# Softmax of a windowed attention stack: scaling, subtraction and sums on VectorE, or sixteen exponentials with row sums on ScalarE

**Profiler page.** How to read it: one execution, slowest core, us unless ns; L and a number is a source line. 1 busy time by engine, 2 the same in 40 slices (tenths; PEclk the granted TensorE clock), 3 DMA queues, 4 the chain that set the end, 5 groups by cost and what they waited for, 6 DMA issues and landing times.

```text
span 6056.7 us, 163278 instructions
## 1 busy us (share of the span) xinstructions
PE 4590.5 (76%) x63963; PEld 2760.8 (46%) x63995; DVE 4637.2 (77%) x9748; ACT 2338.1 (39%) x4021; POOL 1723.4 (28%) x1461
## 2 busy tenths in 40 slices
PE   4555787888878888888655546878888887878887
PEld 1222355555555555555411113555555554555554
DVE  3444788888888888888645456888888888888886
ACT  1221344444444444444222213444444444444443
POOL 1000233333333333333200002333333333333332
PEclk6666899999999999999866667999999999999999
DMA  2111001101111010110111110011010110100100
GB/s 64 17 17 17 15 26 33 36 24 40 30 33 33 26 41 26 35 34 23 38 15 20 16 20 21 24 34 37 24 41 27 34 37 23 41 27 25 34 24 23
DMA packets 144574, 174.60 MB, mean 29 GB/s; under 512 B 40323, under 2 KB 90367, under 8 KB 142303
## 3 DMA queue, kind: packets, MB, share of 16 engines
q1 hardware_dynamic: 143838, 163.88, 11.0%
HBM read 54.35 MB, written 8.78 MB: 10 GB/s over the span
## 4 chain that ended last, share of the span: by engine, by line
DVE 54%; PE 19%; issue 17%; DMA 4%; ACT 4%; SPq 1%; DVEq 1%; ACTq 0%
DVE ROTB L598 6%; DVE ROTB L592 5%; DVE QN L633 5%; DVE SA L300 4%; DVE SS L586 4%; DVE MXS L617 4%; DVE SMS L638 4%; DVE PB L621 3%; PE M L751 2%; DVE ON L658 2%; PE S L892 2%; PE R L774 2%; DVE SA L311 2%; DVE SY L314 2%; DVE SA L309 2%
## 5 line engine op out<-in xcount | busy, mean ns | idle before, releaser
L1199 POOL TENSOR_TENSOR QN<-ROTB 128x512 f32<-128x512 f32 x768 | 975.8, 1271 | 2431.8 <-DVE ROTB L598 2387.7
L847 PE MATMUL R<-W,XS 128*128 (+1 forms) x1536 | 798.2, 636 | 44.9 <-issue 24.8
L1081 ACT ACTIVATE ROTB<-R 128x512 f32<-128x512 f32 x768 | 434.7, 591 | 930.8 <-PE R L847 930.8
L586 DVE TENSOR_REDUCE SS<-ROTB 128x8 f32<-128x512 f32 x768 | 522.1, 680 | 324.7 <-ACT ROTB L1081 229.4
L1212 POOL TENSOR_TENSOR QN<-QN,SY 128x512 f32<-128x512 f32 x384 | 574.8, 1515 | 457.3 <-DVE SY L314 457.3
L1091 ACT ACTIVATE PB<-PB 128x512 f32<-128x512 f32 x384 | 241.7, 629 | 894.2 <-DVE PB L621 894.2
L892 PE MATMUL S<-KT,QT 64*32 64x64 f32 x24576 | 481.2, 230 | 59.9 <-issue 59.5
L1169 POOL TENSOR_TENSOR TAB<-CON,QSC 128x256 f32<-128x256 f32 x198 | 144.1, 729 | 1336.0 <-DVE Y L330 1336.0
L592 DVE TENSOR_TENSOR ROTB<-R,TAB 128x512 f32<-128x512 f32 x768 | 522.4, 680 | 0.0
L598 DVE TENSOR_TENSOR ROTB<-R,TAB 128x512 f32<-128x512 f32 x768 | 522.2, 680 | 0.0
L473 DVE TENSOR_REDUCE MXA<-M 128x1 f32<-128x512 f32 x512 | 329.3, 686 | 250.6 <-PE M L751 239.8
(11 more groups left out here) (165 smaller groups left out, 7919.1 us busy)
## 6 DMA issues: line engine op xcount, KB each, us to landing
VT<-VT SPq DMA_DIRECT2D x960, 64.0 KB
VT<-VT SPq DMA_DIRECT2D x192, 192.0 KB
W<-in_L_ffn_Wqkv_dram SPq DMA_DIRECT2D x12, 1536.0 KB, 6.6
WO<-in_L_ffn_Wo_dram SPq DMA_DIRECT2D x12, 512.0 KB, 4.5
WO<-in_L_ffn_Wo_dram SPq DMA_DIRECT2D x24, 256.0 KB, 5.3
scr_parts<-GG SPq DMA_DIRECT2D x8, 768.0 KB, 3.7
VT<-scr_parts SPq DMA_DIRECT2D x48, 128.0 KB
W<-in_L_ffn_W_dram SPq DMA_DIRECT2D x12, 341.0 KB, 2.9
```

The source lines that it names most:

```text
L586: vec.reduce_sum(SS[:, 8 * j:8 * j + 8], SQ[:, bk, :].rearrange("p (h f) -> p h f", f=LD), axis=AX)\
L847: ten.matmul(QBK[j % 2], XS[:, 128 * m:128 * m + 128], W[:, (step // B) % 2, T * j:T * j + T], start=True, stop=True).then_inc(qk_mm, 1)
L1081: sca.activation(SQ[:, j % 2, :], QBK[j % 2], ACT.Square).then_inc(sq_done, 1)
L1199: gp.tensor_tensor(out=QN[:, j, :], in0=T1[:, j % 2, :], in1=T2[:, j % 2, :], op=ALU.add)\
```

**Old kernel.**

| | before |
|---|---|
| median of three runs | 6067.42 us |
| the profiled execution's span | 6056.7 us |
| lowest of the timed runs | 6052.69 us |
| VectorE busy | 4637.2 us (77%) |
| TensorE busy, matmuls | 4590.5 us (76%) |
| ScalarE busy | 2338.1 us (39%) |
| GpSimd busy | 1723.4 us (28%) |
| VectorE's share of the chain that ended last | 54% |
| TensorE's share of that chain | 19% |
| ScalarE's share of that chain | 4% |
| VectorE busy from 500 to 2900 us (first pass of the stack) | 2027.31 of 2400 us |

**Reference program.**

```python
q, k, v = split(x @ Wqkv)                  # 16 heads of 64 features
q = l2norm(q) * qs                         # t / max(norm(t), 1e-12)
k = l2norm(k) * ksc
q = q * cos * scale + rotate_half(q) * sin * scale
k = k * cos * inv   + rotate_half(k) * sin * inv
# windows of 32 queries, each sees 64 keys (its own window and the one before)
sim = einsum('bhwie,bhwje->bhwij', bq, bk2) * 8.0
sim = where(mask, -finfo.max, sim)         # at most 32 positions back, none ahead
attn = softmax(sim, -1)
out = einsum('bhwij,bhwje->bhwie', attn, bv2)
x = out @ Wo + x
```

**Change tried.** The query vectors are no longer scaled by their inverse norm before the scores. The inverse norms are copied instead, into RQ, in the order in which the score banks hold the heads (the lower 64 rows hold the two slots exchanged). The maximum is taken negated and multiplied by RQ to NB. The exponential is applied in sixteen pieces of 128x64, each read from PSUM, with RQ as scale, NB as bias and the row sum accumulated to SMS. VectorE's subtraction, its query scaling and its row sums are left out.

```diff
@@ VectorE
                             for sl in range(2):
                                 dve.wait_ge(s_mm, 2 * G - 1 + sl)
                                 sc = SB[sl][:, :].rearrange("p (h k) -> p h k", k=LD)
-                                vec.tensor_reduce(out=MXS[:, sl, :], in_=sc, op=ALU.max, axis=AX)\
+                                vec.tensor_reduce(out=MXS[:, sl, :], in_=sc, op=ALU.max, axis=AX, negate=True)\
                                    .then_inc(max_done, 1)
-                                dve.wait_ge(max_done, 2 * G - 1 + sl)
-                                dve.wait_ge(d_mm, seen(2 * (G - 1)))
-                                vec.tensor_tensor(out=PB[:, :, sl, :], in0=sc,
-                                                  in1=MXS[:, sl, :].unsqueeze(2).broadcast_to([128, HP, LD]),
-                                                  op=ALU.subtract).then_inc(sub_done, 1)
+                            dve.wait_ge(max_done, 2 * G)
+                            dve.wait_ge(rq_done, 2 * G)
+                            dve.wait_ge(exp_done, seen(2 * (G - 1)))
+                            vec.tensor_tensor(out=NB[:, :, :], in0=MXS[:, :, :], in1=RQ[:, pn % 2, :, :],
+                                              op=ALU.mult).then_inc(nb_done, 1)
                         if cur:
                             chunk(2)
                             chunk(3)
                             dve.wait_ge(ss_done, 4 * G + 4)
                             rsqrt(SV[:, :], SY[:, :], SA[:, :], SS[:, :], ALU.max, 1e-24, rn_step, RN * G,
                                   k_norm, seen(2 * G))
-                            dve.wait_ge(rot_add, 4 * G + 2)
-                            for j in range(2):
-                                v = QN[:, j, :].rearrange("p (h f) -> p h f", f=LD)
-                                vec.tensor_tensor(out=v, in0=v, in1=SY[:, 8 * j:8 * j + 8].unsqueeze(2)
-                                                  .broadcast_to([128, 8, LD]), op=ALU.mult).then_inc(q_norm, 1)
+                            for half in range(2):
+                                ps = slice(64 * half, 64 * half + 64)
+                                by_slot = SY[ps, 0:NH].rearrange("p (h z) -> p z h", z=2)
+                                vec.tensor_copy(RQ[ps, n % 2, :, :], by_slot if half == 0 else by_slot[:, ::-1, :])\
+                                   .then_inc(rq_done, 1)
                         if has_prev:
-                            for sl in range(2):
-                                dve.wait_ge(exp_done, 2 * G - 1 + sl)
-                                vec.reduce_sum(SMS[:, sl, :], PB[:, :, sl, :], axis=AX).then_inc(sum_done, 1)
-                            dve.wait_ge(sum_done, 2 * G)
+                            dve.wait_ge(exp_done, 2 * G)
                             dve.wait_ge(on_ready, seen(2 * (G - 1)))
                             vec.reciprocal(RSS[:, :, :], SMS[:, :, :]).then_inc(rs_done, 1)
@@ TensorE
                         if has_prev:
-                            pe.wait_ge(exp_done, 2 * G)
                             for z in range(2):
+                                pe.wait_ge(exp_done, 2 * G - 1 + z)
...
                                 if j == 0 and has_prev:
-                                    pe.wait_ge(sub_done, 2 * G)
+                                    pe.wait_ge(exp_done, 2 * G)
                                 if j >= 2 and has_prev:
                                     pe.wait_ge(on_ready, 2 * G - 3 + j)
                                 if j < 2:
-                                    pe.wait_ge(q_norm, 2 * G + j + 1)
+                                    pe.wait_ge(rot_add, 4 * G + j + 1)
@@ ScalarE
                         if has_prev:
-                            for sl in range(2):
-                                act.wait_ge(sub_done, 2 * G - 1 + sl)
-                                sca.activation(PB[:, :, sl, :], PB[:, :, sl, :], ACT.Exp).then_inc(exp_done, 1)
+                            act.wait_ge(nb_done, G)
+                            act.wait_ge(d_mm, seen(2 * (G - 1)))
+                            for z in range(2):
+                                for hp in range(4 * z, 4 * z + 4):
+                                    for sl in range(2):
+                                        last = sca.activation(PB[:, hp, sl, :], SB[sl][:, LD * hp:LD * hp + LD], ACT.Exp,
+                                                              bias=NB[:, sl, hp:hp + 1],
+                                                              scale=RQ[:, pn % 2, sl, hp:hp + 1],
+                                                              accum_out=SMS[:, sl, hp:hp + 1])
+                                last.then_inc(exp_done, 1)
```

More of the change, by code:

```diff
@@ L152, in hybrid_kernel @@
         RSS = sb("RSS", [128, 2, HP])
+        RQ = sb("RQ", [128, 2, 2, HP])
+        NB = sb("NB", [128, 2, HP])
         GG = sb("GG", [128, FT, T])
@@ L251, in hybrid_kernel @@
         rn_step = sem("rn_step")
-        q_norm = sem("q_norm")
+        rq_done = sem("rq_done")
         k_norm = sem("k_norm")
@@ L258, in hybrid_kernel @@
         max_done = sem("max_done")
-        sub_done = sem("sub_done")
+        nb_done = sem("nb_done")
         exp_done = sem("exp_done")
-        sum_done = sem("sum_done")
         rs_done = sem("rs_done")
@@ L571, in body @@
                         k = LN_STACK[ph] + i - 1
+                        pn = (n - 1) % BLK
                         def gated(t, step, par):
```

**Predicted.** VectorE was taken as fullest, the remaining loop running through other engines; 3.3 us later against 3.7 us sooner left 0.4 of 23.8 us per block, 192 times, near 80 us off 6,067: 5,990 us, range 5,690 to 6,340.

**Effect.** The edit cost 11.3% of the run time.

The kernel became slower: 6749.09 us (median of three runs, 6748.02 to 6752.14) against 6067.42 us, a ratio of 1.1134 with a 95% interval of 1.1106 to 1.1161. That is 682 us more, 3.55 us for each of the 192 blocks.

A forecast was written before the change was run, and what follows sets the result against it.

The forecast's parts named there:

- both steps: Per block: VectorE's next chunk put off by about 3.3 us, next scores after the key scaling's start 3.7 us sooner.
- VectorE bounds the kernel and its relief pays: In the stack VectorE is the fullest engine; the change takes some 4.4 us net per block from it, not all gain.
- the forecast's own terms: VectorE per block: scalings 2.2 us, subtractions 1.4, sums 1.3 taken out; three small operations of about 0.2 us each added.
- the assumed 0.2 each: Three small operations given back to VectorE per block, claimed at about 0.2 us each.
- The price of one piece: One of sixteen exponentials in a row on ScalarE: 0.32 us with its sum, 5.1 us in all per block.
- The part up to the inverse root: Sixteen exponentials ahead of the squares in ScalarE's queue put off VectorE's next chunk by about 3.3 us.
- The part behind the inverse root: From GpSimd's key scaling's start to the next scores: about 5.3 us instead of 9.0, 3.7 us less per block.
- the last division: VectorE work behind the inverse root, named with scalings and sums as delaying the next scores; forecast without them: 5.3 us.
- The break-even at 0.34 us a piece: Price of one exponential with its sum: break-even near 0.34 us; 0.25 saves about 290 us, 0.42 loses about 230.
- The forecast's own slow case: Reading the sum drains ScalarE's pipeline each time: sixteen pieces take 6.7 us, the third chunk waits, about 6,300 us.

**Why the prediction was wrong.**

The forecast was 5,990 us, a small gain; measured were 6749 us. The main cause of the slowdown is the run of sixteen small exponentials per block, each with a scale column, a bias column and an accumulated sum. With two wide exponentials in their place the kernel took 5698 us, so the pieces cost 1,051 us, and the rest of the change gains 367 us.

The block falls into two parts: from the first maximum to the inverse root, which holds the exponentials, and from there to the next block's first maximum. Means over the stack's blocks in each trace, in us; "run" is the time from the first exponential to the squares behind it in ScalarE's queue, and "TensorE filled" is the changed kernel with extra matmuls of constants in TensorE's idle time:

| kernel | time | first maximum to first exponential | run | first maximum to inverse root | inverse root to next maximum |
|---|---|---|---|---|---|
| before | 6067 | 1.5 | 2.0 | 7.6 | 16.3 |
| changed | 6749 | 2.7 | 6.1 | 13.0 | 14.5 |
| two wide exponentials | 5698 | 2.6 | 1.3 | 8.1 | 14.1 |
| pieces without the sums | 6387 | 2.6 | 4.7 | 11.5 | 14.1 |
| pieces without the columns | 6105 | 2.7 | 3.2 | 10.2 | 14.1 |
| changed, TensorE filled | 6596 | 2.5 | 6.1 | 12.9 | 13.8 |
| before, with pieces from SBUF | 6418 | 3.1 | 3.8 | 11.1 | 14.6 |

In the kernels with VectorE's relief, what the first part gains or loses is nearly what the run gains or loses. The forecast had the first part 3.3 us longer and the second 3.7 us shorter; they came out 5.4 us longer and 1.8 us shorter. So both steps failed, each by about 2 us a block, and the small gain turned into a loss of 3.6 us.

- **That VectorE bounds the kernel and its relief pays.** Right. With cheap exponentials the relief was worth 367 us, 1.9 us a block. VectorE's busy time fell by 3.4 us a block where 4.4 were forecast (the forecast's own terms add up to 4.3). One of the two RQ copies took 0.17 us and the other 0.92, not the assumed 0.2 each.
- **The price of one piece, estimated at 0.32 us.** Measured: 0.38 us. The estimate came from a copy without columns and had no row for columns or sum. Taken apart by runs: 0.20 us without the two columns (6105 us), 0.29 us without the sum (6387 us). So of 0.38 us the two columns are 0.18 and the read of the sum 0.09. Taken out alone, the columns give back 644 us and the sums 362 us; no run took out both, so that the two add up to nearly the 1,051 us of the pieces is no proof that they do so together. The Trainium skill, "ScalarE: Activation LUTs", section "What ACT_TABLE_LOAD costs", states about 93 ns for each per-partition pointer operand; two are 186 ns, and these traces agree (0.38 against 0.20 us).
- **The part up to the inverse root, forecast 3.3 us longer.** Measured 5.4 us longer. The run grew by 4.1 us, of which 1.0 us is the dearer price. The term that the forecast left out is the start: the first exponential now begins 1.2 us later (2.7 against 1.5 us behind the first maximum), since it waits for both maxima and the bias product, where it used to follow the first subtraction. The table load, which slipped behind a wait in 42 of the 48 steps, is 0.3 us of that (51 us in all when one wait was taken out).
- **The part behind the inverse root, forecast 3.7 us shorter.** It shrank by 1.8 us. The forecast took from it the scalings, the sums and "the last division", and let the next scores follow GpSimd's key scaling after 5.3 us. But the change keeps the division, and the second RQ copy waits beside the key scaling. The next scores began 8.9 us after the key scaling's start before, 7.9 us in the changed kernel and 7.0 us even with two wide exponentials, so the pieces explain only part of it; GpSimd's two key scalings themselves even fell from 3.0 to 2.1 us. What stands there is TensorE's fixed queue and ScalarE's copies: behind the exponentials come the transposes, in their steps the Wo product and the feed-forward's products, then the product with the values, which also waits for copies by ScalarE, and the next projections. That work used to be hidden beside VectorE. TensorE's share of the chain rose from 19% to 41%, and it is 41% with two wide exponentials too. No run took a single piece of this queue out, so the share of each isn't known.
- **TensorE's clock was left out.** In 700 to 2700 us TensorE waited 268 us in all for the exponentials, where it had waited 49. The Wo product, 32 matmuls a step, took 9.2 us as a mean (10.2 in the worst steps) where it had taken 7.1, and the mean granted clock in a stretch of the stack fell from 0.92 to 0.83, more of it at 1.2 GHz and not at 2.4. With extra matmuls in the gap the clock was 0.92, the product 7.2 us and the kernel 153 us faster, most of it behind the inverse root (14.5 to 13.8 us a block). The Trainium skill, "TensorE: Matmul & The Clock Gate", section "What's actually happening", says that the throttled state is the default and activity releases it; the filled gap agrees with that.
- **The break-even at 0.34 us a piece.** It was wrong with the parts above: at 0.20 us a piece the kernel, with the norm and maximum left out of its exponentials, still took 6105 us, 0.65% more than before. The forecast's own slow case (6.7 us of pieces, 6,300 us) was too mild for the same reason; 6.1 us of pieces gave 6749 us.

That the pieces slow the kernel by themselves is shown from the other side too: the kernel before, with its subtraction and query scaling kept and only sixteen accumulated pieces without columns (0.24 us each) in place of two exponentials and two sums, took 6418 us, 354 us more than before. It was still 331 us faster than the changed kernel, whose pieces cost 0.38 us.

What stays open: the exact share of each cause, since they were taken out one at a time and overlap; what in the queue of TensorE and ScalarE bounds the second part; and whether the scale column or the bias column is the dearer, since neither was tried alone.

**What to carry to other kernels.**

Folding a scale, a bias and a sum into ScalarE's instruction removes VectorE work but buys it with instruction count: price a small piece by a row that has the same operands (columns, accumulator), and multiply. When an engine off the critical path gets a serial run of work, list everything that stands behind it in its own queue and in TensorE's, and treat the gap it opens on TensorE as a loss of clock too. When a relief is forecast, check which of the named operations the change really takes out, and what the next operation waits for when they are gone. Before a table load, keep only one wait at the function that needs it, or the load can land between two waits.

**What the runs showed of the hardware.**

- An accumulated sum on ScalarE is a second instruction (ACTIVATION_READ_ACCUMULATOR); it puts off the next piece by 0.09 us (0.38 against 0.29 us a piece), and in the records it starts 0.3 us after the start of an exponential of 0.40 us, so before its end.
- Scale and bias columns cost 0.18 us together on a 128x64 exponential (0.38 against 0.20 us a piece).
- The same small exponential, without the columns, came every 0.20 us from PSUM and every 0.24 us from SBUF in place.
- A copy of 64x16 values on VectorE took 0.17 us, and the like copy right behind it 0.92 us, while GpSimd was scaling keys by the tile that both read. The slow one ended 0.03 us after GpSimd's first operation in every one of the 192 blocks; in the kernel with two wide exponentials some began later and took 0.84 or 0.86 us, and ended at the same 0.03 us. So it is the neighbour that sets its time. The same copy without GpSimd beside it was not run.
- GpSimd's product of 128x512 values (the key scaling) took 1.5 us in the two kernels in which VectorE scales the queries beside it, and 1.04 us in the six in which it doesn't.
- Extra matmuls whose results are thrown away made the kernel faster, 6596 against 6749 us, with the mean granted clock of a stretch at 0.92 against 0.83.
